# Eight further experts' weights held in dead buffers, and low-rank folding moved to the first three experts

## The edit

Eight experts, 4 to 11 in order of work, get weight buffers of their own in rooms that are dead at that time: the context tile, its transpose, the turned activations and two projection weights. The ring of four then serves experts 0 to 3 and 12 to 31. Two of the eight are loaded with the first folding tiles; the other six are loaded after the folded tiles have been written back, since four of the rooms are the folding tiles' own. The folding tiles move to the transpose and the turned activations. The eight foldings are done in experts 0 to 2 (2, 3 and 3) instead of 1 to 6, the four write-backs follow in one place, and the ring's loads for experts 12 to 15 are issued just ahead of them.

```diff
-        fold = [v[:, WROW * k:WROW * (k + 1)] for v in (spare, ctxT[:, :, :, :].rearrange("p c b s -> p (c b s)")) for k in range(2)]
+        spare_2 = ctxT[:, :, :, :].rearrange("p c b s -> p (c b s)")
+        spare_3 = turned_buf[:, :]
+        fold = [v[:, WROW * k:WROW * (k + 1)] for v in (spare_2, spare_3) for k in range(2)]
+        held_w = [spare[:, WROW * k:WROW * (k + 1)] for k in range(2)] + fold + \
+            [v[:, :, :].rearrange("p k d -> p (k d)")[:, 0:WROW] for v in (wkv2, wkv3)]
...
-        FOLD_BY = ((1, (0, 1)), (2, (2, 3)), (3, (4,)), (4, (5,)), (5, (6,)), (6, (7,)))
-        FOLD_BACK_AT = (3, 4, 6, 8)
+        FOLD_BY = ((0, (0, 1)), (1, (2, 3, 4)), (2, (5, 6, 7)))
+        HELD = len(held_w)
+        HELD_SOON = 2
...
+        def is_held(k):
+            return 4 <= k < 4 + HELD
+        def ring(k):
+            return k if k < 4 else k - HELD
+        def raw_w(k):
+            return held_w[k - 4] if is_held(k) else e_w[ring(k) % 4]
...
+                elif ring(k) < 8:
+                    sp.wait_ge(sem("ew_lo"), ring(k) - 3)
                 else:
                     sp.wait_ge(sem("ew_lo"), k - 3)
-                sp.dma_start(e_w[k % 4], a["w1"][expert_at(k)]).then_inc(sem("slot_in", k % 4), 16)
+                sp.dma_start(e_w[ring(k) % 4], a["w1"][expert_at(k)]).then_inc(sem("slot_in", ring(k) % 4), 16)
+
+            def held_weights(k):
+                sp.dma_start(held_w[k - 4], a["w1"][expert_at(k)]).then_inc(sem("held_in"), 16)
...
             def loads_1():
-                for k in range(4):
+                for k in range(3):
                     expert_weights(k)
                 sp.wait_ge(sem("a1_pv"), 2)
-                for k in range(LORA_T):
+                for k in range(2):
                     sp.dma_start(fold[k], a["w2"][k]).then_inc(sem("fold_in", k), 16)
+                for k in range(4, 4 + HELD_SOON):
+                    held_weights(k)
+                sp.wait_ge(sem("gu_done"), halves(1) + 2)
+                for k in range(2, LORA_T):
+                    sp.dma_start(fold[k], a["w2"][k]).then_inc(sem("fold_in", k), 16)
+                expert_weights(3)
                 for k in range(3):
                     expert_rows(k)
                 for k in range(E1):
-                    if k >= 1 and k + 3 < E1:
+                    if k == EARLY - 1:
+                        for n in range(4):
+                            expert_weights(4 + HELD + n)
+                    if k + 3 < E1 and ring(k + 3) >= 8:
                         expert_weights(k + 3)
                     if k >= 1 and k + 2 < E1:
                         expert_rows(k + 2)
+                    if k == EARLY - 1:
+                        for n in range(LORA_T):
+                            fold_back(n)
+                        sp.wait_ge(sem("folded_out"), 16 * LORA_T)
+                        for n in range(4 + HELD_SOON, 4 + HELD):
+                            held_weights(n)
                     if k >= 2:
                         last_row(k - 2)
-                    if k in FOLD_BACK_AT:
-                        fold_back(FOLD_BACK_AT.index(k))
...
             def expert_split(k):
 
-                act.wait_ge(sem("slot_in", k % 4), 16 * (k // 4 + 1))
+                if is_held(k):
+                    act.wait_ge(sem("held_in"), 16 * (HELD_SOON if k < 4 + HELD_SOON else HELD))
+                else:
+                    act.wait_ge(sem("slot_in", ring(k) % 4), 16 * (ring(k) // 4 + 1))
```

More of the change, by code:

```diff
@@ L306, in build @@
         h_16 = ctxT[:, :, :, :].rearrange("p c b s -> p (c b s)")[:, 0:T].bitcast(F16).rearrange("p (k i t) -> p k i t", k=2, i=2)
-        fold = [v[:, WROW * k:WROW * (k + 1)] for v in (spare, ctxT[:, :, :, :].rearrange("p c b s -> p (c b s)")) for k in range(2)]
+        spare_2 = ctxT[:, :, :, :].rearrange("p c b s -> p (c b s)")
[3 more added lines that the diff above has]
+            [v[:, :, :].rearrange("p k d -> p (k d)")[:, 0:WROW] for v in (wkv2, wkv3)]
         diags = [v.rearrange("p (t i q) -> p t i q", i=TOP1, q=P) for v in
-                 (spare, ctxT[:, :, :, :].rearrange("p c b s -> p (c b s)")[:, 0:2 * T])]
+                 (spare, spare_2[:, 0:2 * T])]
         wb16 = wb[:, :, :].rearrange("p a b -> p (a b)").bitcast(F16)
@@ L412, in norm_at, with ring_loads @@
             return 2 * s + h if s < 6 else 12 + 2 * h + s - 6
+        def is_held(k):
[4 more added lines that the diff above has]
+            return held_w[k - 4] if is_held(k) else e_w[ring(k) % 4]
+        def ring_loads(slot):
+            return len(range(slot, E1 - HELD, 4))
         def tiles(L):
@@ L603, in loads_1 @@
                     sp.wait_ge(sem("served", i), 16 * CT * len(range(i, E1, 3)))
-                sp.wait_ge(sem("folded_out"), 16 * LORA_T)
                 for t in range(B):
@@ L1063, in expert_split @@
                     act.wait_ge(sem("e_down"), k - 2)
-                nc.scalar.activation(e_split[k % 3][:, 0, :], e_w[k % 4], ACT.Copy, scale=WSCALE).then_inc(sem("ew_hi"), 1)
+                nc.scalar.activation(e_split[k % 3][:, 0, :], raw_w(k), ACT.Copy, scale=WSCALE).then_inc(sem("ew_hi"), 1)
             def expert_x(k):
@@ L1470, in half_gate_up @@
                 else:
-                    pe.wait_ge(sem("slot_in", k % 4), 16 * (E1 // 4 + KEPT_AT[p] + k // 4 + 1))
+                    pe.wait_ge(sem("slot_in", k % 4), 16 * (ring_loads(k % 4) + KEPT_AT[p] + k // 4 + 1))
                 for n, read, done in ((0, "silu_done", "gate_mm"), (1, "gated", "gu_done")):
@@ L2562, in back_diagonals @@
             def back_diagonals(t):
-                if t == 0:
-                    dve.wait_ge(sem("folded_out"), 16 * LORA_T)
                 for i in range(TOP1):
@@ L2582, in expert_split @@
                 dve.wait_ge(sem("ew_hi"), k + 1)
-                nc.vector.scalar_tensor_tensor(e_split[k % 3][:, 1, :], e_w[k % 4], WSCALE, e_split[k % 3][:, 0, :],
+                nc.vector.scalar_tensor_tensor(e_split[k % 3][:, 1, :], raw_w(k), WSCALE, e_split[k % 3][:, 0, :],
                                                ALU.mult, ALU.subtract).then_inc(sem("ew_lo"), 1)
```

## The computation

```python
# layer 1, feed-forward (C = 256 rows per expert)
topk_w, topk_ids = top_k(softmax(x @ gate_w), 4)
buf = zeros(32, C, 256).at[sorted_eid, pos].set(x[tok], mode='drop')   # scatter into seats
g, u = split(einsum('ech,ehf->ecf', buf, w13), 2)
eo = einsum('eci,eih->ech', silu(g) * u, w2)                           # experts
routed = zeros_like(x).at[tok].add(eo[sorted_eid, pos] * weight)       # and back
# layer 2, feed-forward, experts 0 and 1 only
gate += x @ Ga @ Gb;  up += x @ Ua @ Ub;  out += mid @ Da @ Db
```

## Baseline

| what | value |
|---|---|
| measured, median of 3 | 996.9 us |
| profiled execution's own time | 998.29 us |
| its span in the profile | 996.5 us |
| PE busy | 849.1 us (85%) |
| VectorE (DVE) busy | 669.8 us (67%) |
| ScalarE (ACT) busy | 531.7 us (53%) |
| GpSimd (POOL) busy | 307.4 us (31%) |
| seat scatter, 32 indirect DMAs issued from | 245.7 to 286.6 us |
| mean DMA rate over the span | 130 GB/s |

### Its profile

The page is one execution under the profiler, slowest core; times in us unless marked ns, Lnnn a source line. Parts: engine busy times, 40 slices in busy tenths (PEclk is TensorE's granted clock), DMA queues, the critical chain, the costliest instruction groups (busy, mean ns, idle before and its releaser), DMA issues.

```text
span 996.5 us, 17173 instructions
## 1 busy us (share of the span) xinstructions
PE 849.1 (85%) x6369; PEld 527.2 (53%) x6369; DVE 669.8 (67%) x1410; ACT 531.7 (53%) x852; POOL 307.4 (31%) x253
## 2 busy tenths in 40 slices
PE   5867999867478787888879999888889899999997
PEld 3334556454346565564545555555445556565654
DVE  6986988789735787275364588758777657744444
ACT  5923345446346887055668643664446885433332
POOL 2002343312763556203045661102445335100000
PEclk9978999988789999796989999999999999999999
DMA  8951443202366875502014452112445445433332
GB/s 291 368 166 39 144 128 109 94 17 73 134 230 208 257 236 162 183 35 64 2 64 128 127 175 84 59 34 64 135 152 160 128 128 167 151 96 108 99 98 88
DMA packets 60367, 129.12 MB, mean 130 GB/s; under 512 B 9315, under 2 KB 25073, under 8 KB 60290
## 3 DMA queue, kind: packets, MB, share of 16 engines
q1 hardware_dynamic: 55682, 119.17, 38.7%
q0 software_dynamic: 4608, 8.94, 2.4%
HBM read 83.95 MB, written 48.27 MB: 133 GB/s over the span
## 4 chain that ended last, share of the span: by engine, by line
PE 45%; DVE 20%; issue 14%; ACT 11%; POOL 5%; DMA 4%; SPq 0%; POOLq 0%; ACTq 0%; DVEq 0%
PE ps L1477 18%; PE ps L1493 9%; DMA arena<-seats 3%; POOL seats L737 2%; PE ps L1856 2%; DVE x L2367 2%; PE ps L1564 2%; PE ps L1842 1%; PE ps L1776 1%; POOL arena L706 1%; ACT arena L1322 1%; DVE ctx_sb L2351 1%; DVE stats L2063 1%; PE ps L1421 1%; PE ps L1750 1%
## 5 line engine op out<-in xcount | busy, mean ns | idle before, releaser
L1477 PE MATMUL ps<-turned_buf,wb 128*128 128x512 f16 x576 | 134.3, 382 | 2.5 <-DVE ctx_sb L2351 2.0
L1477 PE MATMUL ps<-turned_buf,W 128*128 128x512 f16 x576 | 134.0, 383 | 2.5 <-POOL W L759 1.3
L2351 DVE SCALAR_TENSOR_TENSOR ctx_sb<-ps,ctx_sb 128x512 f32<-128x512 f32 x96 | 66.2, 689 | 100.7 <-PE ps L1477 73.0
L2358 DVE TENSOR_TENSOR ctxT<-ctx_sb,ctxT 128x512 f16<-128x512 f32 x96 | 73.0, 761 | 64.0 <-ACT ctxT L1033 63.5
L1033 ACT ACTIVATE ctxT<-ctx_sb 128x512 f16<-128x512 f32 x96 | 60.2, 627 | 96.2 <-DVE ctx_sb L2351 96.1
L756 POOL TENSOR_SCALAR W<-W 128x768 f32<-128x768 f32 x32 | 69.7, 2178 | 130.8 <-ACT wb L1045 67.0
L1025 ACT ACTIVATE ctx_sb<-ps 128x512 f32<-128x512 f32 x96 | 57.2, 596 | 95.9 <-PE ps L1477 95.7
L1421 PE MATMUL ps<-turned_buf,W 128*128 128x512 f16 x360 | 87.7, 397 | 3.4 <-issue 2.7
L1477 PEld LDWEIGHTS ps<-turned_buf,W 128*128 128x128 f16 x576 | 55.9, 99 | 64.0 <-issue 4.9
L1477 PEld LDWEIGHTS ps<-turned_buf,wb 128*128 128x128 f16 x576 | 55.7, 99 | 63.6 <-DVE ctx_sb L2351 3.4
L744 POOL DMA_INDIRECT slots<-arena x64 | 64.3, 1005 | 52.7 <-ACT arena L1096 39.5
(11 more groups left out here) (423 smaller groups left out, 1675.2 us busy)
## 6 DMA issues: line engine op xcount, KB each, us to landing
W<-in_w SPq DMA_DIRECT2D x75, 384.0 KB, 3.6
seats<-k_st SPq DMA_DIRECT2D x8, 1152.0 KB, 10.9
arena<-seats SPq DMA_DIRECT2D x32, 288.0 KB
kept<-W SPq DMA_DIRECT2D x24, 384.0 KB, 4.1
kept<-wb SPq DMA_DIRECT2D x24, 384.0 KB, 4.2
W<-kept SPq DMA_DIRECT2D x24, 384.0 KB, 3.0
wb<-kept SPq DMA_DIRECT2D x24, 384.0 KB
wb<-in_w SPq DMA_DIRECT2D x16, 384.0 KB, 3.6
```

What stands on the lines that cost most here:

```text
L1477: last = nc.tensor.matmul(bank(4 + n), w4[k % 4][:, w, n * D + c * P:n * D + (c + 1) * P], x16[:, i, c, half * HALF:(half + 1) * HALF], st ...
L2351: nc.vector.scalar_tensor_tensor(h_g[:, g % 2, :], bank(5), 1.0 / WSCALE, h_s[:, g % 2, :], ALU.mult, ALU.mult).then_inc(sem("gated"), 1)
L2358: nc.vector.tensor_tensor(h_16[:, g % 2, 1, :], h_g[:, g % 2, :], h_16[:, g % 2, 0, :], ALU.subtract)\
```

## Forecast, written ahead of the run

From expert 3 on, the chain of seat-row fetches, TensorE, ScalarE and SyncE's waits was taken to set the pace. 13 us lost minus 6 and 3.5 won back made about 3.5 us slower: 1000.0 us, range 991 to 1005.

## Measured

Slower: a run takes 1.2% more time than it did.

With the change the kernel takes 1009.89 us (median of four runs, 1006.72 to 1011.81), beside 997.17 us before: a ratio of 1.0115, 95% interval 1.0085 to 1.0144. By the ratio it is some 11.5 us slower; the two medians lie 12.7 us apart. The profiled execution took 1011.81 us, its span is 1010.0 us against 996.5 us.

What follows compares the result with a forecast made beforehand.

Steps and rivals of the forecast that it cites:

- 13 us lost in a burst of transfers: Before gate-and-up of expert 4: SyncE's transfers ahead of the rows of expert 5 make it begin 13 us late, near 311.5.
- 6 and 3.5 us won back: Experts without weight loads: four steps to expert 8 take 11.6 instead of 17.5 us; experts 8 to 15 give 7 x 0.5.
- the length of the burst: SyncE's queue before the rows of expert 5: 6.4 MB at 353 GB/s, 18 us, plus 3 us for the wait.
- The lull: SyncE's full wait for the four fold-backs, ahead of the six held weights: 3 us allowed.
- the end of the scatter: Before the rows of expert 3: the last part of the scatter into the seats lands at 289.98 us.
- 2.9 us for an expert without weight loads: Experts 4 to 15: 2.9 us each, near ScalarE's own 2.76 us, instead of 3.43 us.
- Experts 15 to 31 run as before: Last experts, after those without weight loads: no change, so no term in the sum.
- The opposite end: Transfers after the scatter overlap running experts and cost only some 4 us; 9.5 us gained stand, near 991 us; faster: chance 0.28.

## Looking back

### Why the prediction was wrong: the direction held, two terms were mis-sized

The forecast was 3.5 us slower, 1000.0 us, in 991 to 1005. It was 1009.89 us, 11.5 us slower by the ratio. The prediction added up 13 us lost in a burst of transfers, 6 and 3.5 us won back by experts that run without weight loads.

**The main cause**, as forecast in kind: once the last tokens have been scattered into the seats, SyncE issues in one row four weights for the ring of buffers, four write-backs of folded tiles, a wait until these have landed, and six held weights, and what experts 4 to 6 need next stands behind it. TensorE waited 17.5 us for seat rows between 286 and 318 us, 3.7 us before the change. Without the write-backs and their wait (layer 2 then reads unfolded tiles), all else kept, the kernel took 1000.19 us (1.0025 of before instead of 1.0115). With only the two weights held that are loaded before the scatter, so without the six late loads and the wait, it was 1.0036. So the loss needs both, write-backs and loads behind them; the wait between them fell away in either run, and what it costs alone is not shown. The order of the seat rows is only a part: with the rows put ahead of the burst the time was still 1.0085 of before, since ScalarE then stood 14.6 us until all held weights had landed.

**First step that failed: the length of the burst.** The prediction took 6.4 MB at 353 GB/s, 18 us, and 3 us for the wait, and set the gate-and-up product of expert 4 at 311.5 us, 13 us late. It began at 315.28, 16.8 us late. Of this 1.4 us were there at expert 2 already, ahead of the burst, where the moved foldings run. From the issue of the rows of expert 3 at 288.78 to the landing of those of expert 5 at 314.33, 25.5 us passed and not 21. In them the DMA moved 7.34 MB and not 6.4: 0.4 MB went over GpSimd's queue, and by the difference some 0.5 MB belong to the rows of experts 6 and 7, which SyncE issued close behind those of expert 5. The mean was 287 GB/s. The lull was as allowed; in the DMA's rate from 288 to 318 us (40 slices of 0.75 us) it is the run of 33, 0, 0 and 49 near 302 to 305 us:

```profile
GB/s 98 110 92 298 308 346 315 259 324 221 278 394 412 413 417 404 415 316 214 33 0 0 49 262 365 373 299 274 274 373 365 406 403 404 348 123 12 0 0 0
DMA packets 3154, 7.50 MB, mean 250 GB/s; under 512 B 600, under 2 KB 601, under 8 KB 3152
```

The rate is above 353 GB/s in thirteen of these slices; what pulls the mean of the burst down is the lull, the start and the slices of 214 to 348. The write-backs landed at 304.1, and the rows of expert 5, issued at 307.55 behind six weights, took 6.78 us; rows at 344.10 took 3.66. A small misreading went the other way: the prediction put the end of the scatter at 289.98, but SyncE's timeline of the kernel before has the rows of expert 3, which wait for it, at 289.09, and those of expert 4 at 289.98. The Trainium skill (DMA: Bandwidth & Descriptors, Queues, rings and completion order) says that each of the DMA engines takes the descriptors of one ring in their order; the trace agrees in that the last held weight, issued at 306.39, landed at 313.58 and the rows of expert 5, issued behind it, at 314.33. Its remark that a later transfer can end its write before an earlier one is not shown by any run here.

**Second step that failed: 2.9 us for an expert without weight loads.** The prediction took it as near ScalarE's busy time, 2.76 us. The pace was 3.16 us (319.32 to 344.58 us for experts 5 to 13). What sets it is a loop over three engines, which stands in the chain after 319 us: ScalarE's split of the weights 0.85, VectorE's split 0.96, behind it in VectorE's order the low half of the gated values 0.35, the down product that needs these 0.84, and ScalarE's next split waits for that product, since the split weights have only three buffers: 3.00 us, and 0.15 us between them. No engine fills it alone, ScalarE comes nearest with 8.45 of 10 us. The Trainium skill (Perfetto Trace Analysis, Optimization Strategy) advises to take the busiest engine of a regime, find its gaps and the semaphore that ends them; in this trace the gaps of ScalarE before the split, 4.3 us in eight waits from 318 to 343 us, are ended by the down product. So the stretch gave back less: 17.5 us became 13.5 from expert 4 to 8 (4.0 and not 6), 24.7 became 23.2 from 8 to 15 (1.4 and not 3.5). From 4 to 5 it took 4.04 us, at a low clock of TensorE; the last two steps, 13 to 15, took 3.72 and 3.75 us, after the ring's loads had begun again at 343.42.

**What held.** Experts 15 to 31 run as before, 53.7 us against 54.5; in the six traces of the experiments this stretch took 53.6 to 58.3 us, so a difference of 0.8 says nothing. The measured terms of the profiled executions, 16.8 - 4.0 - 1.4 - 0.8, give the 10.6 us by which the last gate-and-up is late. The stretch from there to the end of the span is 2.9 us longer in the one trace, but between 598.5 and 605.4 us in the same six traces (601.3 before, 604.2 after), so nothing is put down to the change there.

**Where the expected gain went.** The weights' traffic was worth little to the experts. With the foldings left out and all eight weights loaded by 250 us the kernel took 994.06 us, and the kernel before without foldings 992.83 us. The DMA fell from 0.83 to 0.49 busy from 320 to 330 us, the loop stayed, and experts 4 to 15 won 2.4 us (35.57 instead of 37.93); the ring's four loads, issued in a row, had cost expert 3 4 us before. The moved foldings alone, with no weights held, took 1.0030 of before: in its trace expert 4 is 4.9 us late behind four write-backs in a row, which the lighter experts 4 to 15 give back, no more.

**The opposite end** that the prediction named, a burst overlapped by running experts, near 991 us, did not come: VectorE and ScalarE need the rows and the split weights as much as TensorE, and worked 1.4 to 2.7 us in each of the three windows from 290 to 320 us.

Open is how the parts of the burst would do apart: it was not tried to issue the six held loads, or the ring's four, one by one behind the rows, nor to hold the two early weights with the foldings and write-backs spread over the experts as before the change.

### What to carry to other kernels

Loading ahead pays only where the load sets the pace: read from the chain which loop repeats (here split, split, low half, product, 3.15 us) before relieving another part. Where one engine issues transfers in program order, a wait put among them is charged to everything behind it; write down, for each transfer that the next step needs, the bytes and waits ahead of it, and what other engines and later fetches will put beside it. A buffer that is only free after a write-back is not a dead buffer at the moment the write-back is issued.

### What was not expected of the hardware

After TensorE's long wait the granted clock was low just where the work came back: 0.50, the lower of its two levels (1.2 GHz), from 305 to 318.6 us, and 1.00 (2.4 GHz) from 318.7 on. The gate-and-up at 315.48 took 2.56 us; one with the same twelve matmuls at clock 1.00 took 1.31 us (the one at 359.63 us). So a stall of 12.3 us cost about 1 us more after its end: 4.04 us from expert 4 to 5, and 3.19 from 5 to 6.

The DMA moved 365 to 406 GB/s in five slices, 3.75 us, while the held weights and rows came in, and 394 to 417 GB/s in six slices while ring weights and write-backs moved, above the 353 GB/s that the prediction took for a full DMA. Yet over the 25.5 us of the burst its mean was 287 GB/s.
